# A two-pass expert layer around a test-time memory: y from halves, first-chunk transposes on TensorE, a new order at the front, and matmuls on constants

### What is the reference?

```python
x = x + 0.5 * ffn(layernorm(x))      # router, top 2 of 8 experts + a shared expert
x = x + memory_attention(layernorm(x))
x = x + 0.5 * ffn(layernorm(x))      # the same weights again

def ffn(t):                          # 4096 tokens x 256, hidden size 512
    p = softmax(t @ router_w + router_b); top 2 of p
    shared = gelu(t @ sw1 + sb1) @ sw2 + sb2
    return shared + sum over the top 2 of p[e] * (gelu(t @ rw1[e] + rb1[e]) @ rw2[e] + rb2[e])

def memory_attention(t):             # 8 chunks of 64 positions, batch 8
    k, v = rmsnorm(silu(t @ wk.T)), silu(t @ wv.T)
    for each chunk: one clipped gradient step with momentum on the memory (w0, w1, ln)
    q = rmsnorm(silu(t @ wq.T))
    return q + rmsnorm(silu(q @ w0.T) @ w1.T) * ln        # the memory after the last chunk
```

### Which lines change?

Four things. (1) y of the memory application is three products of fp16 halves in place of float32 matmuls; w1 and the hidden values are split into halves by ScalarE and VectorE, and the routers of this stage stand one chunk later. (2) The first chunk is transposed by TensorE and copied by ScalarE and VectorE; the second chunk's DMA transpose goes out ahead of the first chunk's rows, and the inputs are loaded ahead of the expert weights, whose splitting for the first expert moves from tile 4 to tile 6. (3) The first key and value projection stands ahead of the last tile's second matmuls, and the gate dots ahead of its eviction. (4) TensorE runs matmuls on constants into a free PSUM bank ahead of the first tile (20) and around the token matmuls of the first routed tiles (24 and 24). The choice weights also move behind the table of slots.

```diff
+            def keep_warm(bank, n):
+                for _ in range(n):
+                    pe.matmul(P[bank][:, :], ones_h[:, :], zero[:, :], start=True, stop=True)
+
+            keep_warm(7, 20)
+            pe.wait_ge(dve_xn.sem, dve_xn.at(0))
+            for c in range(DC):
+                for j in range(NT):
+                    last = pe.transpose(P[4 + c][:, j * 128:(j + 1) * 128], xnf(0)[:, j, c * 128:(c + 1) * 128], ident)
+                last.then_inc(x0_ps.sem, 1)
             router(0, 0)
...
+            pe.wait_ge(gelu_ok.sem, gelu_ok.at(2 * BEFORE[0] - 1))
+            keep_warm(0, 24)
             tokens(0)
+            keep_warm(0, 24)
...
-            drain()
-
             def project_kv(c, j, dst):
...
             for j in range(NT):
                 project_kv(0, j, PA[j])
+            drain()
             pe.wait_ge(y_out.sem, y_out.at(LAST0))
...
             def y_apply(a):
-                pe.wait_ge(zq_h.sem, zq_h.at(a))
-                if a > 0:
+                if a == 0:
+                    pe.wait_ge(wq_l.sem, wq_l.at(0))
+                else:
                     pe.wait_ge(pq_ok.sem, pq_ok.at(a - 1))
+                pe.wait_ge(hq_l.sem, hq_l.at(a))
...
-                                        [(hTq(a)[:, k, tok], w1q[:, k, :]) for k in range(IC)])
+                                        [(hq(a)[:, i, k, tok], w1q[:, l, k, :]) for k in range(IC)
+                                         for i, l in ((0, 0), (1, 0), (0, 1))])
...
-                if M >= 2:
-                    router(1, M - 2)
+                if M >= 3:
+                    router(1, M - 3)
                 y_apply(M)
...
                 if u == 0:
+                    router(1, NM - 3)
                     router(1, NM - 2)
                     positions(2)
```

SyncE, ScalarE and VectorE:

```diff
             load_x(0)
             load_weights(0)
-            load_x(1)
-            load_x(2)
-            load_weights(1)
-            load_x(3)
-            front_out(0, 0)
-            for M in range(4, NM):
+            for M in range(1, NM):
                 load_x(M)
-            load_weights(2)
...
-            for M in range(1, NM):
+            for M in (1, 0, 2, 3, 4, 5, 6, 7):
                 front_out(0, M)
-                if M == 6:
-                    load_weights(3)
+                if M == 0:
+                    load_weights(1)
+                elif M == 3:
+                    load_weights(2)
+            load_weights(3)
...
+            split_weights(0)
+            for c in range(DC):
+                act.wait_ge(x0_ps.sem, x0_ps.at(0, c + 1))
+                copy(fx(0)[:, :, 0, c, :], P[4 + c][:, :].rearrange("p (j t) -> p j t", j=NT)).then_inc(x0_h.sem, 1)
+            front_high(0, 1)
             front_high(0, 0)
-            split_weights(0)
-            front_high(0, 1)
-            split_weights(1)
             for u in range(2 * BEFORE[0]):
                 hidden(u)
                 if u + 2 < NM:
                     front_high(0, u + 2)
+                elif u == 6:
+                    split_weights(1)
...
                     silu(hTq(a)[:, k, :], Z[k][:, :], 1.0 / (SK * SW)).then_inc(zq_h.sem, 1)
+                    if k % 2 == 1:
+                        act.wait_ge(zq_h.sem, zq_h.at(a, k + 1))
+                        to = slice(k - 1, k + 1)
+                        copy(hq(a)[:, 0, to, :], hTq(a)[:, to, :], SH).then_inc(hq_h.sem, 1)
...
-                if u == 4:
+                if u == 6:
                     split_weights(1)
...
-            choice_weights(0)
             place_experts(0)
...
             slot_rows(0)
+            choice_weights(0)
             halve_weights(0)
...
+            gate_dots(0)
             drain()
-            gate_dots(0)
...
+            hidden_low(0)
+            hidden_low(1)
             for M in range(NM):
                 add_memory(M)
                 front_norm(1, M)
-                if NB < M <= NB + 2:
-                    choose(1, 0, M - NB - 1)
+                if M + 2 < NM:
+                    hidden_low(M + 2)
                 if M < NM - 1:
                     front_low(1, M)
+                if M == NM - 2:
+                    choose(1, 0, 0)
+                    choose(1, 0, 1)
```

More of the change, by code:

```diff
@@ L204, in row_of, with turn @@
             return half(dyn[:, at:at + 2048]).rearrange("p (q a i) -> p q a i", a=128, i=2)
+        def turn(f):
+            return 1 - f if f < 2 else f
         gel = dyn[:, 14336:15360].rearrange("p (c t) -> p c t", c=IC)
@@ L268, in macaron_kernel, with dots_g @@
         skv = dyn[:, 12288:14336].rearrange("p (j i) -> p j i", j=NT)
-        dots_g = dyn[:, 14336:17408].rearrange("p (j d) -> p j d", j=12)
+        def dots_g(c):
+            at = 0 if c == 0 else 14336
+            return dyn[:, at:at + 3072].rearrange("p (j d) -> p j d", j=12)
         def m_w1(c):
@@ L287, in macaron_kernel @@
         w0s = half(dyn[:, 15360:16384]).rearrange("p (l c i) -> p l c i", l=2, c=DC)
-        w1q = dyn[:, 16384:17408].rearrange("p (c d) -> p c d", c=IC)
+        w1q = half(dyn[:, 16384:17408]).rearrange("p (l c d) -> p l c d", l=2, c=IC)
         prq = tiles4(ov_lo[:, 4096:5120])
@@ L292, in hTq, with hq @@
             return ov_lo[:, (a % 2) * 2048:(a % 2 + 1) * 2048].rearrange("p (c t) -> p c t", c=IC)
+        def hq(a):
+            at = (8192, 12288)[a % 2]
+            return half(dyn[:, at:at + 2048]).rearrange("p (l c t) -> p l c t", l=2, c=IC)
         at_sm = [0]
@@ L324, in macaron_kernel @@
         spill = ev("weights_spilled", 2 * NU * 16)
-        reload_a, reload_b, reload_c = (ev("shared_expert_reloaded", 32), ev("experts_reloaded", 32),
-                                        ev("experts_567_lo_reloaded", 16))
+        reload_a, reload_b = ev("shared_expert_reloaded", 32), ev("experts_reloaded", 48)
         zdum = ev("dummy_rows_zeroed", 16)
         pool_c, dve_c = ev("pool_constants", 5), ev("dve_constants", 6)
-        rw_h, rw_l = ev("router_hi"), ev("router_lo")
-        sb2_h, sb2_l = ev("sb2_hi"), ev("sb2_lo")
+        small_h, small_l = ev("router_then_bias_hi", 2), ev("router_then_bias_lo", 2)
         w_hi, w_lo = ev("weights_hi", 2), ev("weights_lo", 2)
@@ L339, in macaron_kernel @@
         lg_ps = ev("logits_in_psum", NB)
+        x0_ps, x0_h = ev("first_front_in_psum", DC), ev("first_front_hi", DC)
         rt, wt_ok = ev("router_steps", 23), ev("choice_weights", 3)
@@ L360, in macaron_kernel @@
         m_up = ev("memory_updated", 5)
-        w0h, w0l = ev("w0_hi"), ev("w0_lo")
+        w0h, wq_l = ev("w0_hi"), ev("final_memory_lo", 3)
         s_st, s_mv, s_rs, s_xn = (ev("attn_stats", NT), ev("attn_mean_var", NT), ev("attn_rstd_steps", 2),
@@ L391, in macaron_kernel @@
         zq_ps, zq_h = ev("zT_apply_in_psum", IC), ev("hT_apply", IC)
+        hq_h, hq_l = ev("hT_apply_hi", 2), ev("hT_apply_lo", 2)
         yq_ps, yq_ri = ev("y_apply_in_psum", 2), ev("y_apply_rms_steps", 2)
@@ L426, in front_out @@
                 s = fx_slot(n, M)
-                sp.wait_ge(xl_ok.sem, xl_ok.at(f))
+                sp.wait_ge(xl_ok.sem, xl_ok.at(turn(f)))
                 if n == 0 and M >= 6:
@@ L432, in front_out @@
                     sp.wait_ge(mm1_ps.sem, mm1_ps.at(LAST0))
-                sp.dma_start_transpose(fx(s).rearrange("p j l c t -> p (j l c) t"),
-                                       xhl(f).rearrange("p j l d -> p (j l d)")).then_inc(fx_ld[f % 4].sem, 16)
+                if f > 0:
+                    sp.dma_start_transpose(fx(s).rearrange("p j l c t -> p (j l c) t"),
+                                           xhl(f).rearrange("p j l d -> p (j l d)")).then_inc(fx_ld[f % 4].sem, 16)
                 row = M * 4 * 128 + (1 if M >= NM // 2 else 0)
@@ L559, in _ @@
                 sp.wait_ge(fx_ld[2 + i].sem, fx_ld[2 + i].at(3))
-            sp.dma_start(ov_lo[:, lo_567], sp_lo[:, lo_567]).then_inc(reload_c.sem, 16)
+            sp.dma_start(ov_lo[:, lo_567], sp_lo[:, lo_567]).then_inc(reload_b.sem, 16)
             routed(1)
@@ L705, in router @@
                 if f == 0:
-                    pe.wait_ge(rw_l.sem, rw_l.at(0))
+                    pe.wait_ge(small_l.sem, small_l.at(0, 1))
                 if M % NB == 0 and f > 0:
@@ L743, in mm1 @@
                             pe.wait_ge(reload_b.sem, reload_b.at(0))
-                            pe.wait_ge(reload_c.sem, reload_c.at(0))
                     base = pe.value_load(tab[0:1, 0, t.a:t.a + 1], min_val=0, max_val=E * WE)
@@ L782, in mm2 @@
                 if not t.routed and t.a == 0 and t.b == 0 and t.phase == 0:
-                    pe.wait_ge(sb2_l.sem, sb2_l.at(0))
+                    pe.wait_ge(small_l.sem, small_l.at(0))
                 for m in range(2):
@@ L877, in transpose_w1 @@
                             at = (k % 2) * D + d * 128
-                            last = pe.transpose(PA[2 + b][:, at:at + 128], m_w1(c)[:, d, k * 128:(k + 1) * 128], ident)
```

(72 more changed lines are left out.)

### What did one profiled run look like?

The page is one execution under the profiler, slowest core; times in us unless marked ns, Lnnn a source line. Parts: engine busy times, 40 slices in busy tenths (PEclk is TensorE's granted clock), DMA queues, the critical chain, the costliest instruction groups (busy, mean ns, idle before and its releaser), DMA issues.

```text
span 1233.4 us, 23538 instructions
## 1 busy us (share of the span) xinstructions
PE 1114.5 (90%) x7788; PEld 842.3 (68%) x7788; DVE 744.5 (60%) x1670; ACT 666.8 (54%) x1470; POOL 443.8 (36%) x505
## 2 busy tenths in 40 slices
PE   3993799999978999999999998799988899999996
PEld 2773588888865564555645545366667788888885
DVE  5689343333355878888887795515459433334458
ACT  6883255555544555756657566345545355555552
POOL 4200577777510212122121220111220477777510
PEclk9997799999998999999999999899989899999998
DMA  9672998897521120101201100326537566767557
GB/s 306 135 223 71 205 208 219 220 222 187 115 98 48 52 69 18 52 18 51 69 18 52 29 7 18 71 84 142 98 74 302 112 146 151 150 152 151 120 196 240
DMA packets 191682, 151.03 MB, mean 122 GB/s; under 512 B 155857, under 2 KB 164178, under 8 KB 190802
## 3 DMA queue, kind: packets, MB, share of 16 engines
q1 hardware_dynamic: 176306, 108.16, 34.2%
q0 software_dynamic: 14976, 40.91, 12.4%
q10 hardware_dynamic: 288, 0.46, 0.1%
HBM read 65.61 MB, written 46.66 MB: 91 GB/s over the span
## 4 chain that ended last, share of the span: by engine, by line
PE 70%; DVE 13%; ACT 5%; POOL 4%; DMA 4%; issue 3%; SPq 1%; DVEq 0%; POOLq 0%; ACTq 0%
PE ps L699 17%; PE ps L772 7%; PE ps L774 7%; PE ps L773 7%; PE ps L791 7%; PE ps L792 7%; PE ps L793 6%; PE ps L922 4%; PE ps L955 4%; PE ps L981 3%; DMA dyn<-dyn 2%; DVE dyn L1354 1%; DVE dyn L1531 1%; DVE ov_lo L1864 1%; DVE x L1594 1%
## 5 line engine op out<-in xcount | busy, mean ns | idle before, releaser
L1354 DVE SCALAR_TENSOR_TENSOR dyn<-dyn 128x512 f16<-128x512 f32 (+1 forms) x228 | 160.2, 710 | 279.2 <-ACT dyn L1061 278.9
L1112 ACT ACTIVATE dyn<-ps,cst 128x256 f32<-128x256 f32 x440 | 182.4, 465 | 266.8 <-PE ps L774 256.8
L772 PE MATMUL ps<-dyn,ov_hi 128*128 128x256 f16 x880 | 245.8, 279 | 15.6 <-DMA dyn<-dyn 15.6
L791 PE MATMUL ps<-ov_hi,dyn 128*128 (+1 forms) x880 | 241.1, 274 | 8.3 <-DVE dyn L1354 8.3
L773 PE MATMUL ps<-dyn,ov_hi 128*128 128x256 f16 x880 | 245.8, 279 | 0.0
L774 PE MATMUL ps<-dyn,ov_lo 128*128 128x256 f16 x880 | 245.7, 279 | 0.0
L792 PE MATMUL ps<-ov_hi,dyn 128*128 (+1 forms) x880 | 241.0, 274 | 0.0
L793 PE MATMUL ps<-ov_lo,dyn 128*128 (+1 forms) x880 | 240.9, 274 | 0.0
L612 POOL DMA_INDIRECT dyn<-xd,token x156 | 158.1, 1013 | 161.4 <-DVE token L1557 110.2
L620 POOL DMA_INDIRECT yt<-dyn,dest x156 | 156.2, 1001 | 86.2 <-DVE dyn L1419 44.1
L1061 ACT ACTIVATE dyn<-dyn 128x512 f16<-128x512 f32 (+1 forms) x235 | 154.4, 657 | 25.7 <-DVE dyn L1678 7.0
(11 more groups left out here) (226 smaller groups left out, 1739.0 us busy)
## 6 DMA issues: line engine op xcount, KB each, us to landing
dyn<-yt SPq DMA_DIRECT2D x32, 512.0 KB, 4.6
dyn<-w_experts SPq DMA_DIRECT2D x10, 512.0 KB, 5.1
spill_hi<-ov_hi SPq DMA_DIRECT2D x9, 512.0 KB
spill_lo<-ov_lo SPq DMA_DIRECT2D x9, 512.0 KB
x<-x_in SPq DMA_DIRECT2D x8, 512.0 KB, 6.7
b<-w_experts SPq DMA_DIRECT2D x8, 512.0 KB, 6.0
xd<-dyn SPq DMA_DIRECT2D x8, 512.0 KB, 4.3
qd<-b SPq DMA_DIRECT2D x8, 512.0 KB, 2.7
```

Source lines behind the costliest of these rows:

```text
L772: pe.matmul(dst, we_hi[:, w], moving(0, c), start=c == 0, stop=False)
L791: pe.matmul(dst, hh(u)[:, k, tok], we_hi[:, w], start=k == 0, stop=False)
L1112: act.activation(gel[:, k, :], P[(u % 2) * 2 + g][:, (k % 2) * TR:(k % 2 + 1) * TR], ACT.Gelu, scale=1.0 / (SX * SW), bias=cst[:, bass.ds( ...
L1354: return dve.scalar_tensor_tensor(dst, src, scale, hi, ALU.mult, ALU.subtract)
```

### What were the times without the change?

| | |
|---|---|
| median of three runs | 1235.16 us |
| profiled execution | 1235.46 us, span 1233.4 us |
| TensorE busy | 1114.5 us (90%) |
| VectorE busy | 744.5 us (60%) |
| ScalarE busy | 666.8 us (54%) |
| GpSimd busy | 443.8 us (36%) |
| chain that ended last | TensorE 70%, VectorE 13%, ScalarE 5%, GpSimd 4%, DMA 4% |

### What did the forecast say?

Three stretches were taken as not bound by TensorE alone: front 5 to 6 us gained, first keys zero, memory application 2 to 3 us lost. Together about 4 us gained: 1231 us, range 1222 to 1240.

### Faster or slower?

Change in run time: +0.87%.

The changed kernel takes 1245.17 us (median of four runs, 1243.44 to 1249.01), the kernel before 1235.47 us beside it: a ratio of 1.0087, 95% interval 1.0058 to 1.0115. It is 9.7 us slower, where 4 us less were forecast. The ratios of this document are worked out from all runs of both kernels and not from the two medians, which here give 1.0079.

The account below looks back on a forecast made before the run.

Parts of the forecast that it names:

- added VectorE work: Memory application: the 12.76 us VectorE, GpSimd and ScalarE period was left unchanged, with no cost counted for splitting hidden values.
- The late router: Memory application: moving it saves some 2.5 us ahead of 889.52; the last chunk's y waits, 7 us lost.
- this clock: Memory application, way to a slower kernel: the last chunk's y runs at the low clock, 4 us more.
- The entry of the memory application: Memory application: y's products of halves shorten 8.85 us to perhaps 5.5, but gain only 2 us, at the entry.
- The front: Start of the kernel up to the routed tiles, warm matmuls included: 5 to 6 us gained in sum.
- the choice weights: Front: they leave the VectorE chain that sets when routed tiles may start, about 1 us gained.
- 3 given back: Front, VectorE full from 80 us: first expert's split just ahead and third expert's load waiting cost 3 us.
- The first term: Front: second chunk's transposing DMA goes out earlier, releasing matmuls near 27 us, not 33.7: about 6 us gained.
- That load: Front, way to a slower kernel: the late third expert's load stalls ScalarE for 4 us more.
- The matmuls on constants: Front: warm matmuls save 1 to 2 us before TensorE runs at thirty matmuls in 3 us.
- The first keys: Projection moved ahead of the last expert matmuls: keys still wait for the same VectorE work, zero gain.

### Why was the prediction wrong?

The prediction was 1231 us, range 1222 to 1240, faster with a chance of 0.56; the kernel came out slower, 1245.17 against 1235.47 us. Two steps failed, by some 9 us each: added VectorE work was put at nothing, and the new front was put down as a gain. A third term, a net 4.5 us for the moved router, was charged too high and hid a part of this by luck. Its own sum is slightly off as well: a gain of 5 to 6 us less a loss of 2 to 3 is 2 to 4, not about 4.

**The main cause: a VectorE operation that holds up GpSimd.** The prediction read rightly that the memory application recurs in a chain of VectorE, GpSimd and ScalarE with no TensorE in it, and counted that period as unchanged by the new y. The step that failed is that it put the work which feeds the new y at nothing. To feed the fp16 products VectorE must split the hidden values, two operations of 1.2 us, and the change puts them right behind the statistics of the chunk, at the moment when GpSimd scales them. GpSimd's two steps grew from 0.20 and 1.02 us to 1.08 and 1.88, the period from 12.76 to 14.50 us, over six periods 10.4 us. With one wait added, so that the split starts after GpSimd's steps, the period was 12.76 us again with the same work done, and the ratio to the kernel before fell from 1.0087 to 1.0013: 0.74%, about 9 us. That the added work lengthens the period by its mere amount is ruled out by this run.

The Trainium skill states the mechanism, "SBUF — State Buffer", section "Who interferes with whom": "A DVE instruction with two SBUF inputs contends with a GpSimd instruction that reads SBUF". The trace agrees: the split's inputs are both in SBUF, the first GpSimd step ended at 839.60 us beside the first split operation of 1.2 us begun at 838.35, and both steps got their old lengths back when the two engines no longer met. It could have been foreseen: the profile before has the same two GpSimd operations at 1.08 and 1.86 us at 16 and 17 us, while VectorE splits weights there:

```profile
16.16 2.33 DVE L1354 SCALAR_TENSOR_TENSOR ov_lo<-b,ov_hi 128x1024 f16<-128x1024 f32 x2
16.33 1.08 POOL L592 TENSOR_SCALAR sm<-mv 128x4 f32<-128x4 f32 x1 [1.48 <-DVE mv L1388]
...
17.49 1.86 POOL L594 TENSOR_TENSOR sm<-sm 128x4 f32<-128x4 f32 x1
```

**The late router: right in place, wrong in sum.** Forecast was a stall of 2.5 us saved at the seventh chunk and 7 us lost at the eighth, where the last y would stand behind a router that waits for VectorE: a net loss of 4.5. The stall did go: with the added wait the step to the seventh addition took 12.76 us and not 15.25. The step to the eighth grew from 12.9 to 21.6 us, 8.7 us. The new last y saved less there than was counted. The 8.85 us of the old one, taken as the price, stand at a granted clock of 0.81; the forecast 5.5 is what the new y took at 1.00 (5.42 us). After TensorE's pause of 19.2 us it ran at 0.76 and took 7.07. The prediction named this clock as a way to a slower kernel, at 4 us; it is 1.7. In the kernel's time the place of the router shows less than this step. With the router put back alone the ratio went only from 1.0087 to 1.0060, 3.3 us, within the intervals; with the wait in place as well, from 1.0013 to 1.0010, nothing that can be told. With both undone most of the loss returns at the step before: 19.9 us there, because the choices then stand behind VectorE's waiting split. So the place of the router costs the kernel between nothing and some 3 us, not 4.5.

**The entry of the memory application: right in sign, a little small.** From the last update of the memory to the first addition 28.1 us became 24.8 (792.27 to 820.32, 794.35 to 819.16), 3.2 us less; 2 were forecast.

**The front: wrong sign.** Up to the token matmuls the forecast was 4 us gained: 6 because the second chunk's transposed halves come earlier, 1 from the choice weights, less 3 given back where VectorE is full. The first term failed, because its path was not the one that ended last. The second chunk's router did run early, at 28.9 us against 33.7. But the lead was gone by the first choices, which VectorE begins at 67.41 us and not 64.01: the chain now comes to them through three stores of rows that free ScalarE's buffers, 5.5 to 6.4 us each. With the old front and the added wait they begin at 62.27. ScalarE has all the new copies ahead of its first tile, then waits 9.7 us and not 4.7 for such stores, and 7.9 us and not 2.0 for expert weights, 5.3 of them for the third expert, whose load goes out after the last chunk's rows. That load was named in the prediction as a way to a slower kernel, at 4 us. From the first to the second choices 3.2 us more are lost (29.24 and not 26.03), about the 3 us given back. The choice weights left the chain as forecast, 1.1 us (105.00 to 106.07 us before). The token matmuls start at 122.53 and not 116.99 us. With the old front and the wait the ratio was 0.9970, with the wait alone 1.0013: the new front costs about 5.3 us. Which of its three parts (order of loads, first transposes, later split) costs most was not tried.

**The matmuls on constants: right in size by the trace.** The tiles after the first gather start 3.6 us late (143.64 and not 140.08) and the pass ends 1.9 us late: 1.7 us come back, forecast 1 to 2. The chain shows matmuls of 0.21 us until 144.3 us before, and of 0.11 us from the start after; the granted clock of those 4 us was 0.60 before, and 1.00 in the 3 us from 143 us after. No run left these matmuls out, so the gain is read from the trace alone.

**The first keys: right in size.** Zero was forecast and 0.6 us was lost (1.9 us late at the end of the pass, 2.5 at the first y of the scan). The projection, now first behind a pause, takes 7.52 us at a granted clock of 0.70 and not 5.19 at 1.00, and the matmuls moved behind it run at 0.11 us each and not 0.21.

### What carries over to other kernels?

Before an operation is added to an idle stretch of VectorE, look at what GpSimd does in that stretch; if a chain of waits runs through GpSimd, a split with both inputs in SBUF can lengthen it, here by 1.74 us in every period, and a wait that moved the split by two microseconds gave all of that back. A stage whose chain has no TensorE in it can gain nothing from faster matmuls beyond its entry: the period was 12.76 us with the old y and, once the wait was added, with the new one too. Judge a reorder of transfers by the chain of waits behind it, here three stores that free buffers, and not by the first transfer that comes early.

### What was not expected of the hardware?

The delay of GpSimd was almost all that VectorE had left under way: 0.88 and 0.86 us on steps of 0.20 and 1.02 us, which began at 838.52 and 839.68 us beside two splits that end at 840.68. In the other direction no cost is seen: the two splits took 2.33 us beside GpSimd and 2.36 us when it was idle (837.93 us in the kernel with the wait).
